# A graph and expert layer: the rounding of scaled expert weights moves from ScalarE to GpSimd

**Trace summary.** How to read it: one execution, slowest core, us unless ns; L and a number is a source line. 1 busy time by engine, 2 the same in 40 slices (tenths; PEclk the granted TensorE clock), 3 DMA queues, 4 the chain that set the end, 5 groups by cost and what they waited for, 6 DMA issues and landing times.

```text
span 2285.4 us, 64270 instructions
## 1 busy us (share of the span) xinstructions
PE 2060.1 (90%) x21169; PEld 1805.5 (79%) x21170; DVE 1508.7 (66%) x4194; ACT 1120.6 (49%) x2040; POOL 554.3 (24%) x480
## 2 busy tenths in 40 slices
PE   0189999989999999999999999999299999999996
PEld 0078888877777888888888888888289999999995
DVE  4787676678888777344444444444377777787775
ACT  6756666567767555233333333333144444444442
POOL 4600000034433000023222322233122232222322
PEclk9999999999999999999999999999699999999998
DMA  8324444246665222274545544553653333333332
GB/s 187 115 104 153 172 153 172 103 176 219 215 209 191 122 102 104 77 244 158 156 149 164 165 155 150 156 171 129 136 168 46 51 46 49 48 47 49 48 48 33
DMA packets 128893, 293.81 MB, mean 129 GB/s; under 512 B 41184, under 2 KB 100704, under 8 KB 115536
## 3 DMA queue, kind: packets, MB, share of 16 engines
q1 hardware_dynamic: 83808, 209.08, 28.0%
q0 software_dynamic: 35808, 77.74, 14.3%
q10 hardware_dynamic: 9232, 6.44, 0.9%
HBM read 164.28 MB, written 128.94 MB: 128 GB/s over the span
## 4 chain that ended last, share of the span: by engine, by line
PE 77%; DVE 7%; ACT 5%; issue 5%; DMA 3%; SPq 1%; ACTq 0%; DVEq 0%; POOL 0%; POOLq 0%
PE bank L1026 19%; PE bank L1028 18%; PE bank L1239 12%; PE bank L1255 12%; PE bank L1016 6%; PE bank L1055 6%; ACT work L895 2%; DVE onehots L1439 2%; PE bank L1041 1%; PE bank L1037 1%; DMA arena<-split_d 1%; PE bank L1226 1%; ACT arena L875 1%; ACT arena L819 1%; DVE sel L1607 1%
## 5 line engine op out<-in xcount | busy, mean ns | idle before, releaser
L1028 PE MATMUL bank<-arena 128*128 128x256 f16 x4802 | 1105.4, 273 | 0.0
L1026 PE MATMUL bank<-arena 128*128 128x257 f16 (+1 forms) x4802 | 1105.2, 273 | 0.0
L875 ACT ACTIVATE arena<-bank 128x392 f16<-128x392 f32 x784 | 378.2, 497 | 268.3 <-PE bank L1016 255.6
L1026 PEld LDWEIGHTS bank<-arena 128*128 128x128 f16 x4802 | 468.8, 98 | 46.5
L1028 PEld LDWEIGHTS bank<-arena 128*128 128x128 f16 x4802 | 468.1, 97 | 44.6
L984 ACT ACTIVATE work<-bank,eb1T,cc 128x256 f32<-128x256 f32 x448 | 252.8, 565 | 330.7 <-PE bank L1239 330.7
L1239 PE MATMUL bank<-work,arena 128*128 128x256 f16 x2688 | 368.0, 274 | 1.1 <-DVE work L1710 1.1
L1255 PE MATMUL bank<-arena,work 128*128 x2688 | 366.2, 273 | 0.0
L1016 PE MATMUL bank<-onehots 128*128 128x98 f16 x3136 | 272.2, 209 | 52.6 <-ACT arena L875 35.5
L1016 PEld LDWEIGHTS bank<-onehots 128*128 128x128 f16 x3136 | 211.6, 99 | 106.4 <-DVE onehots L1439 48.6
L1255 PEld LDWEIGHTS bank<-arena,work 128*128 128x128 f16 x2688 | 262.9, 98 | 30.6
(11 more groups left out here) (201 smaller groups left out, 1919.6 us busy)
## 6 DMA issues: line engine op xcount, KB each, us to landing
adj_d<-arena SPq DMA_DIRECT2D x47, 1568.0 KB, 5.4
arena<-adj_d SPq DMA_DIRECT2D x47, 1568.0 KB, 6.4
arena<-in_L_ffn_W SPq DMA_DIRECT2D x32, 512.0 KB, 6.0
work<-in_L_ffn_W POOLq DMA_DIRECT2D x32, 512.0 KB, 5.9
split_d<-work POOLq DMA_DIRECT2D x32, 512.0 KB, 4.8
work<-xs_d SPq DMA_DIRECT2D x56, 256.0 KB, 2.7
arena<-split_d POOLq DMA_DIRECT2D x5, 2048.0 KB, 10.7
arena<-in_x SPq DMA_DIRECT2D x7, 896.0 KB, 6.9
```

The lines of the kernel that those rows point to most:

```text
L875: act.activation(view.rearrange("p a (s n) -> p a s n", n=GRP), cps[j % 2][:, 0:SUB * KW].rearrange("p (s a n) -> p a s n", s=SUB, n=GRP), ...
L1026: pe.matmul(into[:, 0:width], block, table[:, a, 0:width], start=(a == 0), stop=False, skip_group_check=True)
L1028: last = pe.matmul(into[:, 0:D], block, table[:, a, LO[layer]:LO[layer] + D], start=False, stop=(a == NT - 1), skip_group_check=True)
```

**Starting point.**

| what | us |
|---|---|
| median of three runs | 2286.28 (2284.91 to 2287.56) |
| the profiled execution's own time; its span | 2286.91; 2285.4 |
| busy in the span: TensorE, VectorE, ScalarE, GpSimd | 2060.1, 1508.7, 1120.6, 554.3 |
| first and last start of a chunk's scaling on ScalarE | 461.3, 738.9 |
| 461 to 741: TensorE's counts waited for ScalarE's evictions | 24.7 in total, 31 times |
| 461 to 741: VectorE's relu waited for the dense product | 34.1 in total, 16 times |
| one-hot compare of 128x784, mean, in 461 to 741 and in 760 to 865 | 0.986 and 0.557 |
| two relus in a row behind the split (starts) | 802.01 and 817.69 |
| GpSimd subtraction of a chunk, shortest, median, longest | 2.116, 2.424, 4.513 |
| GpSimd memset of 128x1024 in 16 bits | 0.946 |

**Reference program.**

```python
# x (6250, 256); 206,250 edges sorted by dst; 8 experts, top 2
def _sage_conv(x, src, dst, W_l, b_l, W_r):
    summed = segment_sum(take(x, src), dst)
    deg = segment_sum(ones, dst)
    return summed / maximum(deg, 1) @ W_l + b_l + x @ W_r

n = layernorm(x)
h = relu(_sage_conv(n, src, dst, W1_l, b1, W1_r))          # layer 1
x = x + _sage_conv(h, src, dst, W2_l, b2, W2_r)            # layer 2
xf = layernorm(x)
top_w, top_i = top_k(xf @ Wg + bg, 2); top_w = softmax(top_w)
for e in range(8):                                          # experts
    hid = gelu(xf @ E1[e] + eb1[e])                         # 256 -> 1024
    out = out + w_dense[:, e:e+1] * (hid @ E2[e] + eb2[e])  # 1024 -> 256
return x + out
```

**Patch.** The rounding of a scaled chunk to its high half becomes a copy on GpSimd, directly in front of the subtraction, and ScalarE's part ends with the scaling. The wait for the store of the buffer's former content moves along with it.

```diff
@@ split_w, on GpSimd
-            def split_w(e, w, last=False):
+            def split_w(e, w, first=False, last=False):
                 pool.wait_ge(s_high, 4 * e + w + 1)
                 pool.nop().then_inc(s_alone_pool, 1)
+                if not first:
+                    pool.wait_ge(s_whl_out[w % 2], 32 * e + 16 * (w // 2))
+                pool.nop().then_inc(s_alone_pool, 1)
+                pool.tensor_copy(w_hl[w % 2][:, 0:1024], w_in[w % 2]).then_inc(s_cast, 1)
+                pool.wait_ge(s_cast, 4 * e + w + 1)
                 pool.tensor_tensor(w_hl[w % 2][:, 1024:2048], w_in[w % 2], w_hl[w % 2][:, 0:1024], ALU.subtract
                                    ).then_inc(s_low, 1)
...
-            with pool.Fori(0, NE - 1) as e:
+            for w in range(4):
+                split_w(0, w, first=w < 2)
+            with pool.Fori(1, NE - 1) as e:
                 for w in range(4):
                     split_w(e, w)
@@ high_w, on ScalarE
                 act.wait_ge(s_win_w[w % 2], 32 * e + 16 * (w // 2) + 16)
-                if not first:
-                    act.wait_ge(s_whl_out[w % 2], 32 * e + 16 * (w // 2))
                 scale = scl[:, S_E1:S_E1 + 1] if w < 2 else scl[:, S_E2:S_E2 + 1]
-                act.activation(w_in[w % 2], w_in[w % 2], ACT.Copy, scale=scale).then_inc(s_scaled, 1)
-                act.wait_ge(s_scaled, 4 * e + w + 1)
-                act.activation(w_hl[w % 2][:, 0:1024], w_in[w % 2], ACT.Copy).then_inc(s_high, 1)
+                act.activation(w_in[w % 2], w_in[w % 2], ACT.Copy, scale=scale).then_inc(s_high, 1)
```

More of the change, by code:

```diff
@@ L326, in build @@
         s_low = sem("s_low")
-        s_scaled = sem("s_scaled")
+        s_cast = sem("s_cast")
         s_wsplit = sem("s_wsplit")
```

**After the run.** The kernel now needs 0.68% more time.

The changed kernel takes 2301.35 us (median of four runs, 2299.40 to 2303.65) where the kernel before took 2285.60 us beside it: ratio 1.0068, 95% interval 1.0051 to 1.0086. It is 15.75 us slower. The profiled executions differ by 2300.6 - 2285.4 = 15.2 us of span.

What follows compares the result with a forecast made beforehand. The prediction took the loop dense, relu, one-hots 8 and 9, dense as the bound: 13.7 + 2.2 + 3.1 = 19.0 us, 1.3 us over today's tile, about 21 us over 16 tiles. It forecast 2306 us, range 2283 to 2323.

Steps and rivals of the forecast that it cites:

- GpSimd's copy stops VectorE: In layer 1's split tiles, the GpSimd copy was expected to hold up VectorE as the subtraction does, about 2.2 us per tile.
- The copy takes about 1.1 us: Estimated length of the added GpSimd copy, one per chunk, two chunks a tile; no profile row had that copy.
- The copies take 2.2 us of VectorE per tile: Claimed extra VectorE standstill from the copies in each split tile: about 2.2 us.
- The loop from dense over relu and one-hots 8 and 9 to dense: TensorE-VectorE loop in the split tiles: 13.7 us plus 3.1 us today, 0.8 us slack, 19.0 us with the copies.
- ScalarE's relief: 1057 ns of ScalarE removed per chunk; TensorE waits 24.7 us for late evictions, but earlier evictions don't shorten the loop.
- the forecast of a 16.8 us tile: Split tile without VectorE held up by copies: the loop through one-hots 8 and 9 allows 13.7 + 3.1 = 16.8 us.
- The strongest way to not slower: Copy spares VectorE or meets its PSUM-reading operations: some 10 us won, 2276 us; chance of faster by over 0.2%: 0.12.
- The sum: Split-tile loop with copies: 13.7 + 2.2 + 3.1 = 19.0 us, 1.3 us over today's tile; about 21 us over 16 tiles.
- every one of 16 tiles would lose alike: Layer 1's 16 split tiles each lose 1.3 us, about 21 us in all, and nothing behind the stage takes it back.

**Why the prediction was right, and where its size was off.**

The main cause: the copy on GpSimd holds up VectorE's one-hot compares by 0.84 us each, twice per tile, and VectorE has less slack than its wait for TensorE's dense product suggests, since that wait closes a loop: TensorE's dense product, VectorE's relu, the one-hots of batches 8 and 9, their counts on TensorE, the next dense product. The 1.7 us per tile use up the 0.8 us of slack in it and lengthen the tile of the weight-splitting stage (from one relu to the next) by 0.94 us on average, from 17.68 and 17.71 us by turns to 18.62 and 18.65. Fourteen such tiles make 13.1 us, the two at the stage's start and the one at its end 3.1 us more, and the kernel went from 2285.60 to 2301.35 us. With the copy added and ScalarE's rounding kept, the tile was again 18.62 to 18.65 us and the kernel took 2305.85 us: the copy alone makes the loss.

- **GpSimd's copy stops VectorE: right.** The compare of 128x784 goes from 0.56 to 1.40 us when it meets the copy. The Trainium skill, "SBUF — State Buffer", section "Who interferes with whom", says that a VectorE instruction with two SBUF inputs contends with a GpSimd instruction that reads SBUF; the trace agrees, by these 0.84 us and by the 2.48 us that the same compare takes behind the subtraction.
- **The copy takes about 1.1 us: right.** In the trace it takes 1.04 to 1.07 us for over half of the chunks, 1.47 to 1.49 us where it starts beside a compare that keeps its 0.56 us, and 1.231 us on average.
- **The copies take 2.2 us of VectorE per tile: too much, and this is the step that was mis-sized.** They take 1.7 us: one-hots 8 and 9 are ready 15.39 us after the relu, 13.68 us before the change. I charged VectorE with the full length of the copy twice; but it loses only 0.84 us each time.
- **The loop from dense over relu and one-hots 8 and 9 to dense has 0.8 us of slack, and the copies use it up: right.** In the chain of waits of the changed kernel the count of batch 8 follows the compare by 0.06 us. With dense moved one batch earlier in the changed kernel the tile fell to 17.70 us and the kernel to 2283.12 us, level with before; the same move in the kernel before took 0.2 us off the tile and 2.7 us off the kernel.
- **ScalarE's relief is real but not collected: right.** TensorE's waits for ScalarE's evictions fell from 24.7 to 2.0 us, and its waits for one-hots rose from 2.3 to 39.9 us. With ScalarE relieved and the copy left out the kernel took 2272.98 us, 11.7 us under before, so about that much would have been there for a rounding that stops nobody. That figure carries a caveat: the subtraction was about 0.46 us shorter in that run, and its loop closed through one-hots 14 and 15, not through 8 and 9 as the forecast of a 16.8 us tile had it.
- **The strongest way to not slower was priced at 10 us won: too little by its own terms.** A tile of 16.8 us against 17.68 makes 14 us over 16 tiles. It didn't come about, as the copies in the regular tiles fall on one-hot compares, not on an operation that reads PSUM.
- **The sum**: 13.7 + 2.2 + 3.1 = 19.0 us a tile was forecast; 15.4 + 3.2 = 18.6 us came. So 2301.35 us instead of 2306 (the terms make 2307). That every one of 16 tiles would lose alike was simpler than what happened: the two at the stage's start lost 2.3 us together by another chain, through GpSimd's first subtraction and the load behind it, and that they lost about as much as two others is luck.

**What to carry to other kernels.**

Before work goes to GpSimd, look on VectorE's timeline for an instruction that already grows when GpSimd is busy: expect the same of the new work, whatever time GpSimd has to spare. An idle time that ends on another engine is slack only if that engine doesn't itself wait for this one a few steps on; follow the wait once round and add both legs. Where such a loop binds, moving a consumer earlier in the order can be worth more than moving work between engines: dense one batch earlier took 18 us off the changed kernel here, 12.9 us of it in fourteen tiles of the split.

**What the runs showed of the hardware.**

- GpSimd's operation also stops a VectorE copy of one input: L1433, 0.28 us alone, took 2.21 us behind the subtraction. The mean over the accumulators in PSUM met a whole GpSimd copy once, at the stage's start in the changed kernel with dense one batch earlier, and wasn't held up: both its instructions and the copy kept their lengths. A place beside the mean was not tried as a remedy.

```profile
473.74 1.05 POOL L670 CAST work<-work 128x1024 f16<-128x1024 f32 x1
473.80 0.49 DVE L1460 TENSOR_SCALAR meanhl<-bank,rdeg 128x256 f16<-128x256 f32 x1
474.32 0.48 DVE L1461 SCALAR_TENSOR_TENSOR meanhl<-bank,rdeg,meanhl 128x256 f16<-128x256 f32 x1
```

- GpSimd's first subtraction of the stage starts late in both kernels: 7.46 us after the first copy in the changed kernel, and at 471.39 in the kernel before, whose first rounding had ended at 463.56. The Trainium skill, "GPSIMD Engine Reference", section "2.1 Instruction dispatch", says that the first call of freshly loaded code costs some 6 us with no instruction to show for it; the gaps of 7.5 and 7.8 us are of that order, but no run here shows that this is their cause. In the changed kernel ScalarE then waits 2.87 us, once, for the third chunk's load, which is issued behind that subtraction, and this wait lies in the chain that the kernel's time hangs on.
